# Expert stage: search on unscaled scores, the query scale and offset on ScalarE, lengths by TensorE

## The chip, the cores and the metric

The kernel runs on one core of a Trainium2 chip as a single launch. The metric is the device time of one execution in microseconds. Its engines are TensorE (PE; PEld is its weight load), VectorE (DVE), ScalarE (ACT), GpSimd (POOL) and SyncE (SP), each with an instruction stream of its own; they signal each other by semaphores. All of them work on SBUF, an on-chip memory of 128 partitions, and PSUM, whose eight banks take TensorE's results.

## The reference, cut to what matters

The model has a convolutional attention layer, a token attention layer and a layer of retrieved experts. Only the last one changes. For 2048 tokens and 8 heads it makes a query of 256 values, normalises it, splits it in two halves, divides each half by its length, and scores it against 256 normalised keys. The best 16 of each half are combined, the best 16 sums pick the experts.

```python
q = (hidden_states @ Wq.T + bq).reshape(b, s, H, QD)
mu = jnp.mean(q, axis=-1, keepdims=True)
var = jnp.mean((q - mu) ** 2, axis=-1, keepdims=True)
q = (q - mu) / jnp.sqrt(var + 1e-05) * ln_g + ln_b
q0, q1 = (q[..., :HALF], q[..., HALF:])
s0 = jnp.einsum('bshq,eq->bshe', _l2norm(q0), _l2norm(keys0))
s1 = jnp.einsum('bshq,eq->bshe', _l2norm(q1), _l2norm(keys1))
sc0, ix0 = jax.lax.top_k(s0, K)
sc1, ix1 = jax.lax.top_k(s1, K)
cs = (sc0[..., :, None] + sc1[..., None, :]).reshape(b, s, H, K * K)
ci = (ix0[..., :, None] + ix1[..., None, :]).reshape(b, s, H, K * K)
fs, pos = jax.lax.top_k(cs, K)
fi = jnp.take_along_axis(ci, pos, axis=-1)
w = jax.nn.softmax(fs, axis=-1)
inner = jnp.einsum('bsd,bshkd->bshk', hidden_states, expert_down[fi])
out = jnp.einsum('bshk,bshko->bso', jax.nn.gelu(inner, approximate=False) * w, expert_up[fi])
```

`_l2norm` divides by the root of the sum of squares, at least 1e-12. The sums of two places reach 510, so 512 experts are all that can be picked.

## The kernel before, in words

The expert stage goes through the tokens in 16 tiles of 128, tokens on the partitions. Each engine has a loop of its own whose body is `turn(i)`; a turn picks and applies the experts of tile i and prepares the scores of tile i + 1. The order on each engine is written out by hand, and semaphores that count tiles hold the engines together. There is no planner.

Preparing a tile t takes these steps. VectorE normalises the token rows (L1340); TensorE transposes them (`hidden`, L1849), ScalarE copies them out (L925), TensorE multiplies by the query weights into PSUM banks 0 to 3 (`queries`, L1857 for the offset, L1859). VectorE takes mean and variance of the 8 heads (`query_stats`, L1376 and L1379) and one over the root of the variance (`rsqrt`, L165 to L172: an addition, three instructions for a first guess on the bits, three rounds of three), then the shift (L1382). Every instruction of that chain is a `step`: VectorE waits for its own result before the next. ScalarE applies scale and shift on the way out of PSUM into QB (`normalise_queries`, L930, eight instructions). GpSimd multiplies QB by `ln_g` and adds `ln_b` (`affine`, L687 and L689, 128x2048 each). TensorE transposes the 16 halves (L1865), while ScalarE squares each half with a running sum (`squares`, L945, 16 instructions, the squares themselves thrown into QTS); then ScalarE copies the transposed queries to QTS (L949). VectorE turns the sums of squares into inverse lengths (`lengths`, 14 instructions on 16 columns, L165 to L172 and L1388). TensorE scores eight halves against the keys, twice (`scores`, L1872); both times ScalarE copies them to SC, each half multiplied by its inverse length (L964, eight instructions).

A turn on VectorE runs in this order: wait for the scores of tile i, L1340 for i + 1, then `best`: the top eight of each of 16 rows of scores (L1360), their places (L1365), those eight struck out (L1369), the top eight of the rest (L1360), `query_stats(i + 1)`, and their places (L1365). Then the places are cast to float (L1402), values and places of both halves are added in nine instructions (`sums_of_halves`, L1412), cast (L1420), searched (L1423 to L1429) and reduced by the maximum (L1433, L1434; `s_fs_ready` lets ScalarE take the exponential, L953). Then come `lengths(i + 1)`, the lookup of the experts' numbers (L1438 to L1454), the weights (L1457 to L1459), and, from TensorE's transposed copies of them (L1878, L1879), the one-hot patterns with which TensorE sums the weights by expert (L1463 to L1482, L1892).

A turn on ScalarE: `hidden`, `normalise_queries`, the previous tile's output (L937), a staged row (L940), `squares`, `exponentials` (L953, with a table load), `scores`, a share of the one-hot patterns (L970 to L976), and the gelu (L982, with a table load). A turn on TensorE: `hidden(i + 1)`, `queries(i + 1)`, `outputs(i - 1)` (L1900, L1902), `inner(i + 1)` (L1910), `scores(i + 1)`, `experts(i)`. For tile 0 the preparation stands ahead of the loops, with nothing beside it, and the last turn prepares nothing.

SyncE loads the stage's operands in one queue before it starts; `ln_g` and `ln_b` are written to all 128 partitions (1 KB rows). VectorE, TensorE and GpSimd wait for the whole group, the last of which is a table of 1 MB (`in_up`).

Of the kernel before, what the change touches and what calls it, by code (L numbers as in the profile page):

```python
# [21 lines left out]
ALU = mybir.AluOpType  # L22
# [140 lines left out]
def rsqrt(nc, step, y, var, eps, t, hv):  # L163

    step(nc.vector.tensor_scalar(y, var, eps, None, ALU.add))  # L165
    step(nc.vector.tensor_scalar(hv, y, -0.5, None, ALU.mult))
# [8 lines left out]
def build(nc, A, out):  # L175
    ctx = ExitStack()
    with ctx:
# [133 lines left out]
        LG = at(2048, 256)  # L311
        LB = at(2304, 256)
# [152 lines left out]
        s_qg_done = sem("qg_done")  # L465
        s_qn_ready = sem("qn_ready")
# [50 lines left out]
        def _(sp):  # L517
# [86 lines left out]
            for dst, name in ((LG, "f_ln_g"), (LB, "f_ln_b")):  # L604
                sp.dma_start(dst, A[name].partition_broadcast(P)).then_inc(s_d_in, 16)
# [13 lines left out]
        def _(pool):  # L619
# [61 lines left out]
            pool.wait_ge(s_d_in, 128)  # L681

            def affine(t):
                qb = QB.rearrange("p (h d) -> p h d", h=HEADS)
                wide = [P, HEADS, 2 * P]
                pool.wait_ge(s_qa_done, t + 1)
                nc.gpsimd.tensor_tensor(qb, qb, LG.unsqueeze(1).broadcast_to(wide), ALU.mult).then_inc(s_qg_done, 1)  # L687
                pool.wait_ge(s_qg_done, t + 1)
                nc.gpsimd.tensor_tensor(qb, qb, LB.unsqueeze(1).broadcast_to(wide), ALU.add).then_inc(s_qn_ready, 1)  # L689

            affine(0)
            with pool.Fori(0, TILES - 1) as i:
                affine(i + 1)


        @block.scalar
        def _(act):
# [229 lines left out]
            def normalise_queries(t):  # L927
                act.wait_ge(s_qs_ready, t + 1)
                for h in range(HEADS):
# [12 lines left out]
            def squares(t):  # L942
                act.wait_ge(s_qn_ready, t + 1)
                for n in range(2 * HEADS):
                    ins = nc.scalar.activation(QTS[:, n, :], QB[:, P * n:P * (n + 1)], ACT.Square, accum_out=sc[:, n:n + 1])  # L945
                ins.then_inc(s_sq_done, 1)
                act.wait_ge(s_sq_done, t + 1)
                act.wait_ge(s_qt_mm, t + 1)
                nc.scalar.copy(QTS.rearrange("p (n s) t -> p n (s t)", n=4), ps[:, 0:4, :]).then_inc(s_qt_out, 1)  # L949
# [5 lines left out]
            def scores(t, first=False):  # L955

                act.wait_ge(s_rn_ready, t + 1)
                if not first:
                    act.wait_ge(s_best_done, t)
                for r in range(2):  # L960
                    act.wait_ge(s_sc_mm, t * 2 + (r + 1))
                    for n in range(HEADS):
                        s = HEADS * r + n
                        ins = nc.scalar.activation(SC[:, s, :], ps[:, n // 2, PK * (n % 2):PK * (n % 2 + 1)], ACT.Copy, scale=sc[:, 16 + s:17 + s])  # L964
                    ins.then_inc(s_sc_out, 1)
# [18 lines left out]
            def turn(i, first=False, last=False):  # L984
# [7 lines left out]
                if not last:  # L992
                    squares(i + 1)
# [10 lines left out]
            normalise_queries(0)  # L1004
            squares(0)
# [10 lines left out]
        def _(dve):  # L1016
# [355 lines left out]
            def query_stats(t):  # L1372
# [8 lines left out]
                rsqrt(nc, step, sc[:, 96:104], mv[:, :, 1], EPS, sc[:, 104:112], sc[:, 112:120])  # L1381
                nc.vector.scalar_tensor_tensor(sc[:, 120:128], mv[:, :, 0], -1.0, sc[:, 96:104], ALU.mult, ALU.mult).then_inc(s_qs_ready, 1)  # L1382

            def lengths(t):

                dve.wait_ge(s_sq_done, t + 1)
                rsqrt(nc, step, sc[:, 16:32], sc[:, 0:16], 0.0, sc[:, 32:48], sc[:, 48:64])
                nc.vector.tensor_scalar(sc[:, 16:32], sc[:, 16:32], 1e12, None, ALU.min).then_inc(s_rn_ready, 1)  # L1388

            def turn(i, first=False, last=False):  # L1390
# [5 lines left out]
                def others():  # L1396
                    if not last:
                        query_stats(i + 1)

# [3 lines left out]
                dve.wait_ge(s_best_done, i + 1)  # L1403

# [31 lines left out]
                if not last:  # L1436
                    lengths(i + 1)
# [53 lines left out]
            query_stats(0)  # L1491
# [514 lines left out]
```

## Time and profile before

| what | value |
|---|---|
| time, median of 3 runs | 5224.32 us (5221.73 to 5226.63) |
| the profiled execution, its span | 5223.37 us, 5221.6 us |
| PE busy | 4256.2 us (82%) |
| DVE busy | 3830.2 us (73%) |
| ACT busy | 2517.3 us (48%) |
| POOL busy | 707.8 us (14%) |

The page cuts the span in 40 slices and gives the busy share of each in tenths:

```profile
PE   3999999999999999997699867898557565656563
DVE  7788888888888888886332313343759999999998
PEclk7999999999999999998799978998777776777675
```

A digit 9 is 90% or more, and PEclk is the TensorE clock that was granted, in tenths of full speed. The expert stage is the last quarter, from about 3770 us on. The page's busy times are sums over stages with different limits, so they say little of a change in one stage; that is read from the stage's own rows.

In the rows, a timeline's line gives the start and the duration in us, the engine, the line of the kernel, the operation, the tiles written and read with their shapes, how many instructions were merged (x), and in brackets the idle time of the engine ahead of it and what ended it.

### The profile page before, as it was taken

Reading aid. Unit: us, or ns where it says so; the run is one execution under the profiler, and the core shown is the slowest. Engines: PE = TensorE matmul, PEld = TensorE weight load, DVE = VectorE, ACT = ScalarE, POOL = GpSimd, SP = SyncE. Lnnn points to the kernel's source line nnn. Section 1 sums busy time; section 2 is a strip of 40 time slices with the busy share of each in tenths; the row PEclk is TensorE's granted clock in tenths of the full one; section 3 lists DMA queues with packets and bytes.
Section 4 is the critical chain, followed back from the end, with each engine's and each line's share of the span. In section 5 each row is a group of like instructions: output and inputs, shape, how many; then the busy total and the mean of one; then the engine's idle time right before and its main releaser. Section 6 shows DMA issues by size and latency. Waiting matters only on the chain.

```text
span 5221.6 us, 69372 instructions
## 1 busy us (share of the span) xinstructions
PE 4256.2 (82%) x22138; PEld 2535.4 (49%) x22144; DVE 3830.2 (73%) x7971; ACT 2517.3 (48%) x4120; POOL 707.8 (14%) x349
## 2 busy tenths in 40 slices
PE   3999999999999999997699867898557565656563
PEld 2555555555555555553278634454234344434443
DVE  7788888888888888886332313343759999999998
ACT  1677777777777777774211222333032324242322
POOL 1122222222222222220200000000110101010100
PEclk7999999999999999998799978998777776777675
DMA  1000000000000000000200000001000000000000
GB/s 41 2 3 3 2 2 3 2 2 3 3 3 2 3 2 2 3 3 30 76 1 1 9 0 17 19 13 51 21 0 3 4 3 4 3 4 3 4 3 6
DMA packets 39757, 46.37 MB, mean 9 GB/s; under 512 B 19640, under 2 KB 29115, under 8 KB 38335
## 3 DMA queue, kind: packets, MB, share of 16 engines
q1 hardware_dynamic: 38896, 44.16, 2.7%
q8 instruction: 46, 0.75, 0.1%
q14 instruction: 95, 0.78, 0.0%
q10 hardware_dynamic: 720, 0.68, 0.0%
HBM read 36.02 MB, written 8.80 MB: 9 GB/s over the span
## 4 chain that ended last, share of the span: by engine, by line
PE 64%; DVE 29%; issue 3%; ACT 3%; DMA 1%; DVEq 0%; POOL 0%; SPq 0%; ACTq 0%; POOLq 0%
PE psum L1578 12%; PE psum L1589 10%; PE psum L1580 9%; PE psum L1579 9%; DVE arena L1365 4%; PE psum L1744 3%; DVE arena L1360 3%; PE psum L1564 3%; PE psum L1665 2%; PE psum L1664 2%; PE psum L1666 2%; DVE arena L1482 2%; DVE arena L1369 2%; DVE arena L1412 2%; PE psum L1777 2%
## 5 line engine op out<-in xcount | busy, mean ns | idle before, releaser
L1112 DVE SCALAR_TENSOR_TENSOR h_parts<-psum,h_parts 128x1024 fp32r<-128x1024 f32 x1024 | 1206.1, 1220 | 345.8 <-ACT h_parts L748 345.8
L748 ACT ACTIVATE h_parts<-psum 128x1024 fp32r<-128x1024 f32 x1024 | 994.9, 1024 | 556.5 <-PE psum L1564 556.5
L1578 PE MATMUL psum<-h_parts,w_parts 128*128 128x512 f32 x2044 | 900.1, 440 | 2.5 <-DVE h_parts L1112 2.5
L1580 PE MATMUL psum<-h_parts,w_parts 128*128 128x512 f32 x2044 | 809.4, 396 | 0.0
L1579 PE MATMUL psum<-h_parts,w_parts 128*128 128x512 f32 x2044 | 800.6, 392 | 0.0
L1119 DVE TENSOR_SCALAR arena<-psum,vec 128x512 f32<-128x512 f32 x1024 | 740.5, 750 | 2.7 <-PE psum L1580 1.2
L647 POOL TENSOR_TENSOR arena<-arena 128x1024 bf16<-128x1024 bf16 x256 | 488.4, 1908 | 1873.7 <-PE psum L1564 1205.8
L754 ACT ACTIVATE arena<-psum,vec 128x512 f32<-128x512 f32 x1024 | 699.4, 691 | 5.9 <-PE psum L1580 2.6
L1578 PEld LDWEIGHTS psum<-h_parts,w_parts 128*128 128x128 f32 x2044 | 382.0, 187 | 612.2 <-issue 450.8
L1589 PE MATMUL psum<-arena 128*32 128x512 f32 x4096 | 545.5, 605 | 0.9 <-ACT arena L754 0.9
L1580 PEld LDWEIGHTS psum<-h_parts,w_parts 128*128 128x128 f32 x2044 | 383.7, 188 | 90.3
L1579 PEld LDWEIGHTS psum<-h_parts,w_parts 128*128 128x128 f32 x2044 | 385.6, 189 | 43.6
L930 ACT ACTIVATE arena<-psum,sc 128x256 f32<-128x256 f32 x128 | 60.1, 575 | 427.9 <-DVE sc L1382 427.9
L1872 PE MATMUL psum<-arena 128*128 128x256 f32 x512 | 184.7, 539 | 98.7 <-ACT arena L964 50.1
L1859 PE MATMUL psum<-arena 128*128 128x512 f32 x512 | 251.2, 637 | 0.0
L1865 PE MATMUL psum<-ident,arena 128*128 128x128 f32 x256 | 58.7, 424 | 219.2 <-POOL arena L689 219.2
L687 POOL TENSOR_TENSOR arena<-arena 128x2048 f32<-128x2048 f32 x16 | 72.1, 4508 | 1187.5 <-ACT arena L930 1187.5
L1664 PE MATMUL psum<-h_parts,w_high_parts 128*128 128x512 f32 x512 | 201.8, 394 | 25.7 <-DVE h_parts L1189 25.5
L1892 PE MATMUL psum<-arena 128*128 128x12 bf16 x2048 | 138.5, 208 | 90.7 <-DVE arena L1482 90.7
L1872 PEld LDWEIGHTS psum<-arena 128*128 128x128 f32 x512 | 141.2, 282 | 142.1 <-ACT arena L964 56.5
L1564 PE MATMUL psum<-arena 32*128 32x512 bf16 x2048 | 202.1, 385 | 2.7 <-ACT arena L741 2.7
L1365 DVE FIND_INDEX8 arena<-arena 128x8 uint32<-128x256 f32 x512 | 202.5, 419 | 0.0
(285 smaller groups left out, 5707.7 us busy)
## 6 DMA issues: line engine op xcount, KB each, us to landing
arena<-feature_parts SPq DMA_DIRECT2D x512, 2.2 KB
arena<-in_mlp_w SPq DMA_DIRECT2D x2, 4096.0 KB, 14.8
arena<-in_qkv_a SPq DMA_DIRECT2D x8, 768.0 KB, 4.4
arena<-in_x SPq DMA_DIRECT2D x4, 1024.0 KB, 9.9
position_bias<-arena SPq DMA_DIRECT2D x256, 16.0 KB
arena<-position_bias SPq DMA_DIRECT2D x8, 512.0 KB, 3.5
arena<-in_f_q_w SPq DMA_DIRECT2D x1, 4096.0 KB
out_x<-arena SPq DMA_DIRECT2D x16, 256.0 KB, 2.3
```

The source lines that it names most:

```text
L647: nc.gpsimd.tensor_tensor(FM[:, block % 2], fx, fy, ALU.add).then_inc(s_fm_done, 1)
L748: nc.scalar.activation(h1[:, g % 2, 0, two, :], ps[:, two, :], ACT.Relu).then_inc(s_hi_done, 1)
L754: nc.scalar.activation(H2[g % 2][:, n, :], ps[:, bank(4 * g + n), :], ACT.Relu, bias=v("b1")).then_inc(s_h2_act, 1)
L1112: nc.vector.scalar_tensor_tensor(h1[:, g % 2, 1, two, :], ps[:, two, :], 0.0, h1[:, g % 2, 0, two, :].bitcast(F32), ALU.max, ALU.subtract) ...
L1119: nc.vector.tensor_scalar(H2[g % 2][:, n, :], ps[:, bank(4 * g + n), :], v("b1"), 0.0, ALU.add, ALU.max).then_inc(s_h2_dve, 1)
L1365: ins = nc.vector.max_index(places(j, k), values(j, k), src(j))
L1564: ins = mm(ps[:, k, :], WZ[r, :], FM[r, g // 2 % 2, 16 * (g % 2):16 * (g % 2) + 16, :], start=True, stop=True)
L1578: mm(z, w1p[:, 0, :], hi, start=True, stop=False)
L1579: mm(z, w1p[:, 0, :], lo, start=False, stop=False)
L1580: mm(z, w1p[:, 1, :], hi, start=False, stop=True).then_inc(s_z2_done, 1)
L1589: ins = mm(ps[32 * k:32 * k + 32, 7, :], SEL[:, g, :], H2[g % 2][:, k, :], start=(g == 0), stop=(g == GROUPS - 1))
L1872: ins = mm(ps[:, n // 2, (n % 2) * PK:(n % 2 + 1) * PK], QTS[:, HEADS * r + n, :], KT[:, n % 2, :], start=True, stop=True)
```

## The change

- GpSimd no longer takes part in the stage. `ln_g` and `ln_b` are loaded as two columns of 128 partitions (by a strided load of single values), and applied by ScalarE behind the transpose, where the query's index runs over the partitions: two instructions with scale and bias per partition (`affine_and_squares`), in place of the copy L949.
- ScalarE then squares the transposed queries in one instruction into QB. TensorE sums the squares over the partitions: sixteen matmuls with one column of ones, into 16 columns of PSUM bank 7, between the two rounds of scores. ScalarE copies the 16 sums to `sc`.
- ScalarE copies the scores unscaled, one instruction for each eight halves. VectorE searches them so, as a positive factor on a row doesn't change its order, and multiplies the 16 found values of each half by the inverse length afterwards.
- The inverse lengths of tile i and the scales of tile i + 1 come from one chain of roots on 24 columns, between the two searches; `lengths` behind the exponentials goes. The last turn takes the lengths alone.
- New waits: VectorE on the copied sums and on its own inverse lengths; TensorE's `experts` on the copied sums; ScalarE on the sums of TensorE and on the previous inverse lengths.

```diff
@@ -163,6 +163,11 @@
 def rsqrt(nc, step, y, var, eps, t, hv):
 
     step(nc.vector.tensor_scalar(y, var, eps, None, ALU.add))
+    roots(nc, step, y, t, hv)
+
+
+def roots(nc, step, y, t, hv):
+
     step(nc.vector.tensor_scalar(hv, y, -0.5, None, ALU.mult))
     step(nc.vector.tensor_scalar(t.bitcast(I32), y.bitcast(I32), 1, None, ALU.arith_shift_right))
     step(nc.vector.tensor_scalar(y.bitcast(I32), t.bitcast(I32), -1.0, float(0x5F3759DF), ALU.mult, ALU.add))
...
         BQ = at(0, 2048)
-        LG = at(2048, 256)
-        LB = at(2304, 256)
+        LG = at(2048, 2)
+        LB = at(2304, 2)
         VI = at(2560, 512).rearrange("p (h v k) -> p h v k", h=HEADS, v=2)
...
-                sp.dma_start(dst, A[name].partition_broadcast(P)).then_inc(s_d_in, 16)
+                sp.dma_start(dst, A[name].rearrange("(a p) -> p a", p=P), allow_slow_non_contiguous=True).then_inc(s_d_in, 16)
             sp.dma_start(KRAW, A["keys"]).then_inc(s_d_in, 16)
...
             nc.gpsimd.memset(ONES, 1.0).then_inc(s_bq_zero, 1)
-            pool.wait_ge(s_d_in, 128)
-
-            def affine(t):
-                qb = QB.rearrange("p (h d) -> p h d", h=HEADS)
-                wide = [P, HEADS, 2 * P]
-                pool.wait_ge(s_qa_done, t + 1)
-                nc.gpsimd.tensor_tensor(qb, qb, LG.unsqueeze(1).broadcast_to(wide), ALU.mult).then_inc(s_qg_done, 1)
-                pool.wait_ge(s_qg_done, t + 1)
-                nc.gpsimd.tensor_tensor(qb, qb, LB.unsqueeze(1).broadcast_to(wide), ALU.add).then_inc(s_qn_ready, 1)
-
-            affine(0)
-            with pool.Fori(0, TILES - 1) as i:
-                affine(i + 1)
-
 
         @block.scalar
         def _(act):
...
 
-            def normalise_queries(t):
+            def normalise_queries(t, first=False):
                 act.wait_ge(s_qs_ready, t + 1)
+                if not first:
+                    act.wait_ge(s_len_mm, t)
                 for h in range(HEADS):
                     ins = nc.scalar.activation(QB[:, 2 * P * h:2 * P * (h + 1)], ps[:, h // 2, 2 * P * (h % 2):2 * P * (h % 2 + 1)], ACT.Identity,
                                                scale=sc[:, 96 + h:97 + h], bias=sc[:, 120 + h:121 + h])
...
 
-            def squares(t):
-                act.wait_ge(s_qn_ready, t + 1)
-                for n in range(2 * HEADS):
-                    ins = nc.scalar.activation(QTS[:, n, :], QB[:, P * n:P * (n + 1)], ACT.Square, accum_out=sc[:, n:n + 1])
-                ins.then_inc(s_sq_done, 1)
-                act.wait_ge(s_sq_done, t + 1)
+            def affine_and_squares(t):
                 act.wait_ge(s_qt_mm, t + 1)
-                nc.scalar.copy(QTS.rearrange("p (n s) t -> p n (s t)", n=4), ps[:, 0:4, :]).then_inc(s_qt_out, 1)
+                turned = ps[:, 0:4, :].rearrange("p b (h a t) -> p a (b h) t", h=2, a=2)
+                for a in range(2):
+                    nc.scalar.activation(QTS.rearrange("p (h a) t -> p a h t", a=2)[:, a], turned[:, a], ACT.Identity,
+                                         scale=LG[:, a:a + 1], bias=LB[:, a:a + 1]).then_inc(s_qt_out, 1)
+                act.wait_ge(s_qt_out, t * 2 + 2)
+                nc.scalar.activation(QB.rearrange("p (n t) -> p n t", n=2 * HEADS), QTS, ACT.Square).then_inc(s_sq_done, 1)
 
             def exponentials(i):
...
 
-                act.wait_ge(s_rn_ready, t + 1)
                 if not first:
                     act.wait_ge(s_best_done, t)
                 for r in range(2):
                     act.wait_ge(s_sc_mm, t * 2 + (r + 1))
-                    for n in range(HEADS):
-                        s = HEADS * r + n
-                        ins = nc.scalar.activation(SC[:, s, :], ps[:, n // 2, PK * (n % 2):PK * (n % 2 + 1)], ACT.Copy, scale=sc[:, 16 + s:17 + s])
-                    ins.then_inc(s_sc_out, 1)
+                    nc.scalar.copy(SC[:, HEADS * r:HEADS * (r + 1), :], ps[:, 0:4, :].rearrange("p b (n e) -> p (b n) e", n=2)).then_inc(s_sc_out, 1)
+                    if r == 0:
+                        act.wait_ge(s_len_mm, t + 1)
+                        if not first:
+                            act.wait_ge(s_rn_ready, t)
+                        nc.scalar.copy(sc[:, 48:64], ps[:, 7, 0:2 * HEADS]).then_inc(s_len_out, 1)
 
             def one_hot(i):
 
...
                 step(ins)
-                rsqrt(nc, step, sc[:, 96:104], mv[:, :, 1], EPS, sc[:, 104:112], sc[:, 112:120])
+                return nc.vector.tensor_scalar(sc[:, 96:104], mv[:, :, 1], EPS, None, ALU.add)
+
+            def shifts():
                 nc.vector.scalar_tensor_tensor(sc[:, 120:128], mv[:, :, 0], -1.0, sc[:, 96:104], ALU.mult, ALU.mult).then_inc(s_qs_ready, 1)
 
-            def lengths(t):
-
-                dve.wait_ge(s_sq_done, t + 1)
-                rsqrt(nc, step, sc[:, 16:32], sc[:, 0:16], 0.0, sc[:, 32:48], sc[:, 48:64])
-                nc.vector.tensor_scalar(sc[:, 16:32], sc[:, 16:32], 1e12, None, ALU.min).then_inc(s_rn_ready, 1)
+            def inverse_lengths():
+                nc.vector.tensor_scalar(sc[:, 104:120], sc[:, 104:120], 1e12, None, ALU.min).then_inc(s_rn_ready, 1)
 
             def turn(i, first=False, last=False):
 
@@ -1394,13 +1387,25 @@
                     normalise(i + 1)
 
                 def others():
-                    if not last:
+                    if last:
+                        dve.wait_ge(s_len_out, i + 1)
+                        rsqrt(nc, step, sc[:, 104:120], sc[:, 48:64], 0.0, sc[:, 0:16], sc[:, 24:40])
+                    else:
                         query_stats(i + 1)
+                        dve.wait_ge(s_len_out, i + 1)
+                        step(nc.vector.tensor_copy(sc[:, 104:120], sc[:, 48:64]))
+                        roots(nc, step, sc[:, 96:120], sc[:, 0:24], sc[:, 24:48])
+                        shifts()
+                    inverse_lengths()
 
                 best(H8, lambda j, k: VI[:, j // 2, 0, TOPK * (j % 2) + k:TOPK * (j % 2) + k + 8], lambda j: SC[:, j, :],
                      lambda j, k: IX[:, TOPK * j + k:TOPK * j + k + 8], others)
                 nc.vector.tensor_copy(VI[:, :, 1, :], IX.rearrange("p (h k) -> p h k", h=HEADS)).then_inc(s_best_done, 1)
                 dve.wait_ge(s_best_done, i + 1)
+                dve.wait_ge(s_rn_ready, i + 1)
+                found = VI[:, :, 0, :].rearrange("p h (a k) -> p h a k", a=2)
+                scale = sc[:, 104:120].rearrange("p (h a) -> p h a", a=2).unsqueeze(3).broadcast_to([P, HEADS, 2, TOPK])
+                step(nc.vector.tensor_tensor(found, found, scale, ALU.mult))
 
                 def sums_of_halves(n, dst):
 
...
@@ -1433,8 +1438,6 @@
                 step(nc.vector.tensor_copy(sc[:, 64:72], FS2[:, 0, :, 0]))
                 nc.vector.tensor_tensor(FS2, FS2, sc[:, 64:72].unsqueeze(1).unsqueeze(3).broadcast_to(wide), ALU.subtract).then_inc(s_fs_ready, 1)
 
-                if not last:
-                    lengths(i + 1)
                 step(nc.vector.tensor_copy(POS2, POS.rearrange("p a h k -> p a (h k)").unsqueeze(3).broadcast_to([P, 2, HEADS * FIRST, 2])))
                 for n, cand in enumerate((CAND1, CAND)):
                     wide = [P, HEADS * FIRST, cand // 2, 2]
...
 
-            query_stats(0)
-            lengths(0)
+            step(query_stats(0))
+            roots(nc, step, sc[:, 96:104], sc[:, 0:8], sc[:, 24:32])
+            shifts()
             turn(0, first=True)
             with step.loop(TILES - 1, 1) as i:
...
             def scores(t):
-                pe.wait_ge(s_qn_ready, t + 1)
+                pe.wait_ge(s_qa_done, t + 1)
                 for n in range(2 * HEADS):
                     ins = nc.tensor.transpose(ps[:, n // 4, (n % 4) * P:(n % 4 + 1) * P], QB[:, n * P:(n + 1) * P], ident[:, :])
                 ins.then_inc(s_qt_mm, 1)
-                pe.wait_ge(s_qt_out, t + 1)
+                pe.wait_ge(s_qt_out, t * 2 + 2)
                 for r in range(2):
                     if r:
+                        pe.wait_ge(s_sq_done, t + 1)
+                        for n in range(2 * HEADS):
+                            ins = mm(ps[:, 7, n:n + 1], QB[:, n * P:(n + 1) * P], ONES[:, 0:1], start=True, stop=True)
+                        ins.then_inc(s_len_mm, 1)
                         pe.wait_ge(s_sc_out, t * 2 + 1)
                     for n in range(HEADS):
                         ins = mm(ps[:, n // 2, (n % 2) * PK:(n % 2 + 1) * PK], QTS[:, HEADS * r + n, :], KT[:, n % 2, :], start=True, stop=True)
                     ins.then_inc(s_sc_mm, 1)
 
-            def experts(i, first=False):
+            def experts(i, first=False, last=False):
                 pe.wait_ge(s_wt_ready, i + 1)
+                if not last:
+                    pe.wait_ge(s_len_out, i + 2)
                 for n in range(3):
                     nc.tensor.transpose(ps[:, 4, n * P:(n + 1) * P], PICK[:, n, :], ident[:, :])
                 nc.tensor.transpose(ps[:, 7, 0:P], PICK[:, 1, :], ident[:, :]).then_inc(s_wt_mm, 1)
```

## Rows read from the trace of the kernel before

**Rows 1.** Busy time per engine, from the first search to the end: stretch, length.

```profile
3844.00:5222.00 1378.00, 822.77 (x4612) 588.41 (x4612) 1269.61 (x4547) 439.86 (x1255) 135.04 (x30) 0.71 0.01 4
```

**Rows 2.** VectorE lines: duration min/median/max ns; then groups: busy us, mean ns.

```profile
L1402 DVE CAST arena<-arena x16: 293/2174/2180, 3880.9 to 5171.8; 128x256 f32<-128x256 uint32 x16
...
L1412 DVE TENSOR_TENSOR arena<-arena 128x128 f32<-128x128 f32 x42 | 67.1, 1597 | 0.5
...
L1412 DVE TENSOR_TENSOR arena<-arena 128x256 f32<-128x256 f32 x14 | 5.8, 414 | 0.0
```

**Rows 3.** Timeline of VectorE, one turn: start us, duration us.

```profile
4387.04 2.75 DVE L1376 BATCH_NORM_STATS2 bnst<-psum 128x6 f32<-128x256 f32 x8
...
4390.49 0.17 DVE L165 TENSOR_SCALAR sc<-mv 128x8 f32<-128x8 f32 x1
...
4393.13 0.17 DVE L1382 SCALAR_TENSOR_TENSOR sc<-mv,sc 128x8 f32<-128x8 f32 x1
...
4399.64 2.17 DVE L1402 CAST arena<-arena 128x256 f32<-128x256 uint32 x1
...
4408.07 0.54 DVE L1420 CAST arena<-arena 128x160 f16<-128x160 f32 x2
...
4415.16 0.17 DVE L165 TENSOR_SCALAR sc<-sc 128x16 f32<-128x16 f32 x1
...
4417.95 0.29 DVE L1438 CAST arena<-arena 128x256 f16<-128x256 uint32 x1
...
4430.31 0.29 DVE L1459 TENSOR_TENSOR arena<-arena,sc 128x128 f32<-128x128 f32 x1
...
4449.86 0.55 DVE L1340 TENSOR_SCALAR arena<-arena 128x512 f32 x1 [2.51 <-issue]
```

**Rows 4.** Timeline of GpSimd, the same turn.

```profile
4397.16 4.50 POOL L687 TENSOR_TENSOR arena<-arena 128x2048 f32<-128x2048 f32 x1 [77.53 <-ACT arena L930]
4401.74 4.49 POOL L689 TENSOR_TENSOR arena<-arena 128x2048 f32<-128x2048 f32 x1
```

**Rows 5.** Timeline of VectorE, the last turn.

```profile
5171.81 0.29 DVE L1402 CAST arena<-arena 128x256 f32<-128x256 uint32 x1
...
5174.11 0.54 DVE L1420 CAST arena<-arena 128x160 f16<-128x160 f32 x2
```

**Rows 6.** Timeline of ScalarE, the turn of rows 3.

```profile
4393.33 3.76 ACT L930 ACTIVATE arena<-psum,sc 128x256 f32<-128x256 f32 x8 [28.08 <-DVE sc L1382]
...
4411.09 1.87 ACT L949 COPY arena<-psum 128x2048 f32<-128x2048 f32 x1
4412.97 1.28 ACT L953 ACT_TABLE_LOAD   x1
```

**Rows 7.** Timeline of TensorE, the turn of rows 3.

```profile
4365.37 2.07 PE L1857 MATMUL psum<-arena 128*128 128x512 f32 x2 [0.75 <-ACT arena L925]
...
4381.25 3.60 PE L1859 MATMUL psum<-arena 128*128 128x512 f32 x8
...
4389.15 3.74 PE L1910 MATMUL psum<-arena 128*128 128x128 f32 x32
4406.29 3.67 PE L1865 MATMUL psum<-ident,arena 128*128 128x128 f32 x16 [13.40 <-POOL arena L689]
4413.00 5.41 PE L1872 MATMUL psum<-arena 128*128 128x256 f32 x16 [3.04 <-ACT arena L949]
4421.53 6.68 PE L1872 MATMUL psum<-arena 128*128 128x256 f32 x16 [3.12 <-ACT arena L964]
```

**Rows 8.** Where the queries start; behind POOL stands the granted clock.

```profile
4363.00:4368.00 5.00, 3.74 (x7) 1.89 (x8) 5.00 (x16) 0.59 (x1) 0.00 (x0) 0.50 0.01 2
```

**Rows 9.** Timeline of the first tile, ahead of the loop.

```profile
3806.16 3.75 ACT L930 ACTIVATE arena<-psum,sc 128x256 f32<-128x256 f32 x8 [6.88 <-DVE sc L1382]
...
3844.24 0.55 DVE L1340 TENSOR_SCALAR arena<-arena 128x512 f32<-128x512 f32 x1 [17.37 <-ACT arena L964]
```

**Rows 10.** DMA issues: KB each, us from issue to landing.

```profile
arena<-gate SPq DMA_DIRECT2D x1, 8.0 KB, 2.8
```

More of the change, by code:

```diff
@@ L464, in build @@
         s_qa_done = sem("qa_done")
-        s_qg_done = sem("qg_done")
-        s_qn_ready = sem("qn_ready")
+        s_len_mm = sem("len_mm")
+        s_len_out = sem("len_out")
         s_rn_ready = sem("rn_ready")
@@ L992, in turn @@
                 if not last:
-                    squares(i + 1)
+                    affine_and_squares(i + 1)
                 exponentials(i)
@@ L1003, in _ @@
             nc.scalar.copy(KT.rearrange("p a e -> p (a e)"), ps[:, 7, :]).then_inc(s_kt_out, 1)
-            normalise_queries(0)
-            squares(0)
+            normalise_queries(0, first=True)
+            affine_and_squares(0)
             scores(0, first=True)
@@ L1922, in turn @@
                     scores(i + 1)
-                experts(i, first)
+                experts(i, first, last)
             hidden(0)
```

## The prediction

> **What bounds the kernel now.** I read the busy times by slice first: TensorE is near full for the first two thirds of the program, but in the expert stage, its last quarter, VectorE is. The stretch from the first search to the end has VectorE busy 1269.6 of 1378.0 us, TensorE 822.8, ScalarE 439.9, GpSimd 135.0 [rows 1]. The change touches only this stage, so I next followed one turn of its 16 on VectorE [rows 2, 3]. The reader is to see that VectorE runs from instruction to instruction, and that a few of them last far longer than their size explains. The only long gap, ahead of L1340, is 2.51 us at the loop's turn [rows 3], which waits for nothing that the profile shows, and stays. So the price of the change is what it does to VectorE's own row of work, plus what it makes VectorE wait for.
>
> **The stretch to look at** is L1402 and L1412. L1402 casts 128x256 and takes 2174 ns in the median, but 293 at least; the 128x128 form of L1412 averages 1597 ns, nearly four times its 128x256 form with 414 [rows 2]. In the turn shown, L1402 to L1420 lasts 4399.64 to 4408.07, 8.43 us [rows 3]; in the last turn the same ten instructions last 5171.81 to 5174.11, 2.30 us [rows 5]. What differs is GpSimd: in the turn shown it runs its multiply 4397.16 to 4401.66 and its addition 4401.74 to 4406.23 [rows 4], and in the last turn it runs nothing, as there is no next tile. The cast ends 0.15 us after the multiply ends. The addition then covers the first of the nine sums. So GpSimd's 9 us of work hold VectorE for 8.43 - 2.30 = 6.13 us in every turn but the last.
>
> The Trainium skill (SBUF — State Buffer, Who interferes with whom) has it that a VectorE instruction with two SBUF inputs, or a cast in a two-port mode, and a GpSimd instruction that reads SBUF exclude each other for the length of a whole instruction, and that ScalarE and TensorE wait for no one. The trace bears the first half out, with 2174 against 293 ns; by the second, which no row here shows by itself, moving the work to ScalarE would cost VectorE nothing.
>
> **Part by part, VectorE, turns 0 to 14** (15 turns, each preparing the next tile):
> 1. lengths() goes from behind L1434: 14 instructions, from L165 at 4415.16 to L1438 at 4417.95, so 2.79 us [rows 3].
> 2. GpSimd's affine goes: 6.13 us as above [rows 3 to 5].
> 3. The chain of roots grows from 8 to 24 columns and has a copy ahead and a minimum behind. Now 13 steps stand between 4390.49 and 4393.13, 0.203 us each; lengths() with 16 columns has 2.79/14 with one short step, about 0.208 [rows 3]. I take 0.215 for 24 columns. New: the addition of epsilon isn't waited for (0.1), copy and 12 steps 13 x 0.21 = 2.75, shift and minimum 0.2, together 3.05 against 2.72 up to the next search. Costs 0.33 us, between 0.2 and 0.5.
> 4. The found values are multiplied by their scale: one 128x256 f32 multiply with a broadcast operand. The nearest row is L1412's 128x256 form, 414 ns [rows 2], with 0.04 for the wait on itself 0.45. Between 0.30 (the cast of the same size unhindered) and 0.6.
> The waits that VectorE gains are met when it comes to them: the lengths of tile i leave ScalarE before the second half of the scores of i, for which VectorE waits at the head of turn i anyway; s_rn_ready is its own, 30 instructions earlier.
> Sum: 2.79 + 6.13 - 0.33 - 0.45 = 8.14 us a turn, 122.1 us in 15 turns.
> In turn 15 nothing goes and there was no stall: it gets 13 steps of 16 columns (2.7), the minimum and the multiply: +3.2 us.
>
> **Is the rest ready earlier too?** VectorE's 8.14 us count only if nobody else is late. Take the old turn's times. The search is unchanged up to 4390.49, and the queries end at 4381.25 + 3.60 = 4384.85 [rows 7], 2.19 us before VectorE reads them at 4387.04 [rows 3]; this slack stays. Then, new: ScalarE normalises from about 4393.5, 3.76 us, to 4397.3 [rows 6]. TensorE turns QB at once, 3.67 us as in L1865 [rows 7], to 4401.1, where it waited for GpSimd until 4406.29. ScalarE scales and offsets in two passes of half L949's size (1.87 us for 128x2048 [rows 6]), 1.0 us each, to 4403.2; Square, as long as L949, to 4405.1; the table load of 1.28 us [rows 6] to 4406.4. VectorE has the differences for the exponential ready at a moment F, now 4415.16 (L165, the instruction behind L1434). New: the cast starts at 4399.64 + 0.33, L1420 follows 2.30 + 0.45 behind it, and F lies 7.09 behind L1420 as now (4408.07 to 4415.16) [rows 3]: 4409.8. So ScalarE waits for it with 3.4 us to spare. First half of the scores on TensorE: 4403.3 plus 5.41 [rows 7] = 4408.7. Then the sixteen one-column matmuls of the lengths, which no row shows. An f32 matmul stands in the trace as two records; with 128 columns these follow each other at 3.74/32 = 0.117 us (L1910, full clock) or 3.67/16 = 0.23 (L1865, at the low one) [rows 7]. 32 of them take 3.7 to 7.4 us; I take 3.7, as TensorE comes to them from eight matmuls without a pause: 4412.4. ScalarE copies the first scores in one instruction of L949's size, 1.87 us, from F + 0.35 to 4412.1. The second half runs 5.41 to 6.68 us [rows 7] from 4412.5, to 4419.2 at the latest. VectorE needs TensorE next at the weights, F + 12.36 + 0.3 = 4422.5 (L1438 to L1459 as now [rows 3]). Spare: 3.3 us. With the lengths at 7.4 and the first half too at 6.68, TensorE comes at 4424.1: 1.6 us late, 24 us in 15 turns. That is the bound upwards; below, nothing can be gained here, since VectorE waits for nothing.
>
> **Ahead of the loop** everything is in series. From the normalising at 3806.16 to VectorE's start at 3844.24 [rows 9] it now takes 38.1 us. New: 3.75 + transposes 3.67 + two passes 2.0 + first scores 5.4 + lengths 3.7 + second scores 6.0 + copy 1.87, and 0.1 at each of seven hand-overs: 27.1. GpSimd's 9 us, half the scaling and the chain of squares go. Gain 11 us, between 6.8 (lengths 7.4 and half clock) and 13.5.
>
> The two loads of the query scale and offset become strided. The Trainium skill (DMA: Bandwidth & Descriptors, Rules for kernel authors) says of a strided last dimension that it becomes one descriptor per element and should be rearranged; that speaks against the change, by 256 descriptors a load. The trace has a load of 2048 single values, the gate, which landed after 2.8 us [rows 10]. The two loads stand in one queue ahead of 2 MB for which the stage waits, and rows of 1 KB that were written to all 128 partitions go. I count nothing, with 0 to 5.6 us (twice 2.8) for the range.
>
> **Sum.** -122.1 + 3.2 - 11 = -129.9 us. The profiled execution took 5223.37 us (its span is 5221.6), 0.95 under the median of 5224.32. 5223.4 - 129.9 = 5093.5, and against the median about 5094.5. I say 5095. The forecast's own ends: all small terms at their best (8.4 a turn, 13.5 ahead, 3.0 at the end) give 5086; TensorE 1.6 us late, 6.8 ahead and 5.6 for the loads give about 5129.
>
> **Rivals.**
> B. GpSimd isn't what holds VectorE (the reading of the found values, say, is slow by itself), so only lengths() goes: 2.01 us a turn, 30 in 15 turns, with the head and the end -38: 5186. For it: it is what busy times alone suggest. Against it: the last turn with the same instructions, 2.30 us [rows 5].
> C. TensorE becomes the bound by the lengths. If a record of one column takes as long as one of L1872 at the low clock (6.68/16 = 0.42 us), 32 take 13.4 us, the scores end at 4428.8, 6.3 us after VectorE wants the weights: 94 us come back, 5189. For it: sixteen weight loads of f32 with nothing to hide them. Against: L1910's 0.117.
> D. Slower than before: TensorE's clock. The queries start at a granted 0.50 (1.2 GHz) [rows 8]; their first two records take 2.07 us, the last eight, at full clock, 3.60, 0.45 each [rows 7]. If the new spacing of TensorE's work left all 40 at 1.2 GHz, they would take 40 x 0.9 = 36 us from 4365.37, to 4401.4 instead of 4384.85: 16.5 later, 2.19 of them covered, 14.3 a turn, +215: 5310. It decides from 8.14 + 2.19 = 10.3 us of delay on. Against: what TensorE does between the weights and the queries is unchanged.
>
> **How the numbers follow.** Forecast 0.85 (5086 to 5129), B 0.05, C 0.07 (with delays between, from 5130 on), D 0.03. The range for eight in ten is 5084 to 5132: the forecast's ends, and 2 to 3 us for the spread of the runs. A measurement tells some 0.2% (10 us) from no change; A to C are all beyond it. Faster 0.96, same 0.01, slower 0.03.
>
> **What would show it.** In the changed kernel, L1402's successor should take 0.29 us in every turn, none of the sums of halves more than 0.42, and the cast of positions should follow L1434 directly. GpSimd should be idle in the stage. The multiply of found values shows its own price. The prediction is wrong if the first instruction that reads the turned weights (L1463's successor) waits longer for TensorE than now: then C holds, and fifteen times the difference comes back. If the statistics wait for the queries, D holds.

## The result: 3% faster, and 17 us under the range

| kernel | median of its runs | lowest to highest |
|---|---|---|
| before | 5225.48 us | 5221.73 to 5226.84 |
| after | 5066.7 us | 5059.94 to 5070.08 |

The ratio is 0.9696, with a 95% interval of 0.9679 to 0.9712. Forecast were 5095 us and a range of 5084 to 5132: the direction was right, the size wasn't, and the time lies outside. The profiled execution took 5070.08 us, with a span of 5068.2.

Where the time went in both traces. A turn starts with the normalising of the token rows (L1340 before, L1334 after); the last turn has none and is taken from its first maximum to its last addition (L1489 before, L1492 after). Behind that lie 11.85 us before and 11.25 after.

| stretch | before, us | after, us | difference | predicted |
|---|---|---|---|---|
| span's start to the first normalising | 3772.90 | 3779.05 | +6.2 | 0 |
| to the start of turn 0 | 71.34 | 60.95 | -10.4 | -11 |
| turn 0 | 84.28 | 75.86 | -8.4 | -8.14 |
| turns 1 to 13, each | 86.85 | 76.41 | -10.44 | -8.14 |
| turn 14 | 84.19 | 76.49 | -7.7 | -8.14 |
| the last turn | 67.95 | 71.19 | +3.24 | +3.2 |

Turns 1 to 13 gained 2.3 us more than the sum each; turns 0 and 14 lie within 0.5 of it. What was missed is in VectorE's table of waits over the stage (line, what it waited for, us in total, times, longest). Before:

```profile
DVE arena L1340 <- issue: 31.4, 13, 2.7
DVE arena L1475 <- PE psum L1892: 17.4, 20, 1.1
DVE arena L1340 <- ACT arena L964: 17.4, 1, 17.4
DVE arena L1463 <- PE psum L1879: 15.1, 16, 1.2
```

After:

```profile
DVE arena L1334 <- ACT arena L954: 27.4, 1, 27.4
DVE arena L1466 <- PE psum L1889: 18.1, 16, 1.2
DVE arena L1478 <- PE psum L1902: 17.5, 21, 1.1
```

The row that ended on "issue" (VectorE stood idle and waited for nothing that the profile shows), 13 gaps and 31.4 us, is gone. It is the 2.51 us that stand ahead of L1340 in [rows 3], which the prediction read and left where it was. The rows that end on ScalarE (ACT) are the chain ahead of the loop, once. The wait for the turned weights (L1463 before, L1466 after) is 3.0 us longer in all, 0.19 a turn: it lasts as long as TensorE's four transposes of them need, 0.75 us in eight turns of before and in two of after, 1.21 in most of the others.

A second view shows the same stretch from another side: the DMA queues between 3900 and 4900 us (queue, what it carries, packets, MB, share of the 16 engines' time). Before:

```profile
q14 instruction: 57, 0.47, 0.2%
```

After:

```profile
q14 instruction: 3, 0.02, 0.0%
```

A queue that carries instructions was used all through the loop, some five packets a turn, and now is not.

The timeline of VectorE in one turn of after (start, duration), to be held against [rows 3]:

```profile
4374.47 0.54 DVE L1334 TENSOR_SCALAR arena<-arena 128x512 f32 x1
...
4402.06 0.17 DVE L1375 TENSOR_SCALAR sc<-mv 128x8 f32<-128x8 f32 x1
4402.14 0.17 DVE L1396 COPY sc<-sc 128x16 f32<-128x16 f32 x1
...
4405.09 0.08 DVE L1359 MATCH_VALUE_LOAD arena<-arena 128x8 f32 x1
...
4411.53 0.29 DVE L1403 CAST arena<-arena 128x256 f32<-128x256 uint32 x1
4411.86 0.42 DVE L1408 TENSOR_TENSOR arena<-arena,sc 128x256 f32<-128x256 f32 x1
4412.31 1.94 DVE L1417 TENSOR_TENSOR arena<-arena 128x128 f32<-128x128 f32 x9
4414.29 0.54 DVE L1425 CAST arena<-arena 128x160 f16<-128x160 f32 x2
...
4421.16 0.29 DVE L1439 TENSOR_TENSOR arena<-arena,sc 128x128 f32<-128x128 f32 x1
4421.37 0.29 DVE L1441 CAST arena<-arena 128x256 f16<-128x256 uint32 x1
...
4450.96 0.54 DVE L1334 TENSOR_SCALAR arena<-arena 128x512 f32 x1
```

L1334 now has no bracket: nothing is idle ahead of it. The cast and the sums, 8.43 us before, take 4411.53 to 4414.29, 2.76 with the new multiply in them. The cast of positions (L1441) follows the maximum directly. TensorE and ScalarE in that turn:

```profile
4409.02 2.80 PE L1869 MATMUL psum<-ident,arena 128*128 128x128 f32 x16 [3.68 <-ACT arena L923]
4414.21 6.68 PE L1880 MATMUL psum<-arena 128*128 128x256 f32 x16 [2.39 <-ACT arena L939]
4420.73 4.15 PE L1876 MATMUL psum<-arena 128*128 128x1 f32 x32
4424.74 6.53 PE L1880 MATMUL psum<-arena 128*128 128x256 f32 x16
4434.08 0.90 PE L1888 MATMUL psum<-ident,arena 128*128 128x128 f32 x3 [2.81 <-DVE arena L1462]
```

```profile
4411.86 2.30 ACT L939 ACTIVATE arena<-psum,arena 128x1024 f32<-128x1024 f32 x2 [1.89 <-PE psum L1869]
4414.19 1.91 ACT L942 ACTIVATE arena<-arena 128x2048 f32<-128x2048 f32 x1
```

The last row of TensorE decides rival C: it had finished the scores and waited 2.81 us for VectorE's weights (L1462), 4.4 on average over the 15 turns that prepare a tile (2.8 to 6.8). TensorE isn't late.

### The profile page after: what moved, and what is told of

Its sections match the earlier page's. It is cut to its first block, busy times and chain, and to the rows that moved or that the text cites. A ratio compares the mean times of both kernels' runs of the same rounds, so it can differ in the third digit from the quotient of the medians.

```text
span 5068.2 us, 69496 instructions
## 1 busy us (share of the span) xinstructions
PE 4314.7 (85%) x22650; PEld 2596.8 (51%) x22656; DVE 3713.7 (73%) x7807; ACT 2441.3 (48%) x3432; POOL 563.6 (11%) x317
## 4 chain that ended last, share of the span: by engine, by line
PE 66%; DVE 27%; issue 3%; ACT 3%; DMA 1%; DVEq 0%; SPq 0%; ACTq 0%; POOLq 0%; POOL 0%
PE psum L1582 12%; PE psum L1593 10%; PE psum L1584 9%; PE psum L1583 9%; DVE arena L1359 4%; PE psum L1748 3%; DVE arena L1354 3%; PE psum L1568 3%; PE psum L1668 2%; PE psum L1669 2%; PE psum L1670 2%; DVE arena L1485 2%; DVE arena L1363 2%; PE psum L1781 2%; PE psum L1725 1%
## 5 line engine op out<-in xcount | busy, mean ns | idle before, releaser
L1668 PE MATMUL psum<-h_parts,w_high_parts 128*128 128x512 f32 x512 | 203.0, 397 | 25.0 <-DVE h_parts L1183 24.7
L1257 DVE TENSOR_REDUCE sc<-psum 128x1 f32<-128x256 f32 (+5 forms) x128 | 80.8, 673 | 166.6 <-PE psum L1781 166.5
L1669 PE MATMUL psum<-h_parts,w_high_parts 128*128 128x512 f32 x512 | 202.8, 396 | 0.0
L1670 PE MATMUL psum<-h_parts,w_low_parts 128*128 128x512 f32 x512 | 201.9, 394 | 0.0
```

Source lines behind the costliest of these rows:

```text
L1668: mm(z, whi, xhi, start=start, stop=False)
```

## The experiments

Two questions: what the gap of 2.4 us is, and whether the 8 us of the sum came from where the prediction put them. Each expectation names its own theories; their letters are not those of the prediction's rivals.

For the gap: in the compiled program VectorE's loop is 305 instructions before, at places 1758 to 2062 of its stream, and 295 after, at 1732 to 2026. So the change made the loop shorter and also put it somewhere else. To tell these apart, idle steps on VectorE were put ahead of the loop, where they run once.

**After, pushed down by 36 places** (1769 to 2063).

```diff
+            for _ in range(36):
+                step(nc.vector.tensor_copy(sc[:, 80:81], v("one")))
             turn(0, first=True)
```

> The changed kernel with 36 idle steps on VectorE (one-element copies) ahead of its loop over the tiles, put where VectorE waits 27 us for the first scores, so they cost nothing by themselves; nothing within the loop is touched. Theory A (place): the gap of 2.4 us at VectorE's turn back, 13 times before and gone after, depends on where the loop's 295 instructions lie in the program; before they were numbers 1758 to 2062, after 1732 to 2026, here 1769 to 2063. The Trainium skill (Runtime: NRT & Kernel Launch, Instruction fetch mechanics) has blocks of 256 instructions, two of which are held at a time; by it a loop that touches three blocks must fetch the first again at each turn back. A expects the gap back, 13 x 2.4 = 31 us, about 5098. Theory B (length): the gap depends on the loop's length alone, 305 before and 295 after; 5067. Theory C: the gap was a wait for GpSimd or for lengths(); 5067.

5107.16 us (5104.84 to 5111.37), ratio 0.9773 [0.9757, 0.979]: 40 us more than after, with the loop itself unchanged. Its table of waits has the old gap again and a second, smaller one; a timeline of one turn shows both, and the instruction queue, of the page's part 3, is back at the level of before:

```profile
DVE arena L1334 <- issue: 31.9, 13, 2.6
...
DVE arena L1354 <- issue: 7.8, 13, 0.7
```

```profile
4464.34 0.55 DVE L1334 TENSOR_SCALAR arena<-arena 128x512 f32 x1 [2.58 <-issue]
4464.80 0.74 DVE L1354 MAX8 arena<-arena 128x8 f32<-128x256 f32 x2
4466.12 4.67 DVE L1354 MAX8 arena<-arena 128x8 f32<-128x256 f32 x14 [0.57 <-issue]
```

```profile
q14 instruction: 93, 0.76, 0.0%
```

31.9 + 7.8 = 39.7, which is the 40. The steps themselves cost nothing: they lie in VectorE's wait ahead of turn 0, 27.4 us in after and 20.9 here. The loop has the same 295 instructions, so its place does it.

**After, pushed down by 90 places** (1823 to 2117): the same edit with 90.

> The changed kernel with 90 such idle steps ahead of the loop, which then lies at 1823 to 2117; the steps take 18 us of the 27 that VectorE waits there. Theory A: two blocks again, so no gap and 5067, although the loop lies later than in the run with 36. If any later place brings the gap back, or the idle steps themselves cost, 5098 or more. B and C: 5067.

5066.57 us (5063.18 to 5068.3), ratio 0.9691 [0.9675, 0.9707]: as fast as after with none. There is no gap, the instruction queue has its 28 packets again, and the steps have shortened the wait ahead of turn 0 from 27.4 to 11.0 us. More steps cost less than fewer.

```profile
DVE arena L1334 <- ACT arena L954: 11.0, 1, 11.0
```

```profile
q14 instruction: 28, 0.23, 0.0%
```

**Before, pushed down by 50 places** (1809 to 2113, still 305 instructions).

```diff
+            for _ in range(50):
+                step(nc.vector.tensor_copy(sc[:, 80:81], v("one")))
             lengths(0)
```

> The kernel before with 50 idle steps on VectorE ahead of its loop, between the statistics of tile 0 and its lengths, where VectorE waits 17.9 us; the steps take 10. Its loop of 305 instructions moves from 1758 to 1809. Theory A: two blocks instead of three, the 13 gaps of 2.4 us go, 5225 - 31 = 5194. Theory B (length) and C (a wait for what the change removed): the gaps stay, 5225.

5195.06 us (5192.3 to 5197.82), ratio 0.9941 [0.9924, 0.9957]: 33 us faster than before on the same chip, by 50 idle instructions more. L1340 no longer waits for issue, while L1402 has its 2175 ns and turn 0, which never had the gap, its 84.26 us (84.28 before). The queue:

```profile
q14 instruction: 30, 0.25, 0.0%
```

**After with 14 steps more in every turn**, which makes the loop a little longer than that of before, 309 instructions, at 1812 to 2120.

```diff
+                for _ in range(0 if last else 14):
+                    step(nc.vector.tensor_scalar(sc[:, 80:94], sc[:, 80:94], 1.0, None, ALU.mult))
...
+            for _ in range(64):
+                step(nc.vector.tensor_copy(sc[:, 80:81], v("one")))
```

> The changed kernel with lengths() put back as time alone: 14 idle steps of 14 columns behind L1439 in each turn but the last; 64 more ahead of the loop, beside VectorE's wait, put it at 1812 to 2120, within two blocks. Prediction's step 1 (2.79 us a turn on VectorE's path): 15 x 0.207 x 14 = 43 us, 5110, and no gap at the turn back although the loop has 309 instructions, more than before (theory A). By theory B (length) the gaps come back as well: 5141. If TensorE or ScalarE paced the turn: 5067.

5112.18 us (5108.93 to 5114.84), ratio 0.9778 [0.9762, 0.9795]. No wait for issue is in its table. The 64 steps lie in the wait ahead of turn 0 again (10.6 us left), so the 14 cost 45.5 us in 15 turns, 3.0 a turn; lengths() was 14 such steps, priced at 2.79. This loop is the longest of all and has no gap: length alone doesn't make it.

**Before without GpSimd's work.** The query scale and offset are left out: GpSimd's two instructions are made one column wide and keep their places and semaphores.

```diff
-nc.gpsimd.tensor_tensor(qb, qb, LG.unsqueeze(1).broadcast_to(wide), ALU.mult)
+nc.gpsimd.tensor_tensor(sc[:, 81:82], v("one"), v("one"), ALU.mult)
...
-nc.gpsimd.tensor_tensor(qb, qb, LB.unsqueeze(1).broadcast_to(wide), ALU.add)
+nc.gpsimd.tensor_tensor(sc[:, 81:82], v("one"), v("one"), ALU.mult)
```

> The kernel before, with GpSimd's two instructions on 128x2048 made instructions of one column elsewhere, so the query scale and offset are left out of the computation; all waits and VectorE's program stay as they are. If GpSimd's work holds VectorE: L1402 falls from 2.17 to 0.29 us in every turn and the nine sums from 6.18 to 1.94, 15 x 6.13 = 92 us, and 9 us go from the series ahead of the loop: 5225 - 101 = 5124; the gap of 2.4 us at the turn back stays, as the loop lies where it lay (theory A), and stays by length too (B). If GpSimd causes that gap as well (C): 5093. If it does not hold VectorE: 5216, the 9 us alone.

5125.8 us (5122.24 to 5127.43), ratio 0.9807 [0.9791, 0.9824]: 102 us less than before on the same chip, 8.6 of them ahead of the loop (62.75 us to turn 0 for 71.34). The line that took 2174 ns in [rows 2] (duration min/median/max), and the wait of the loop's turn:

```profile
L1402 DVE CAST arena<-arena x16: 293/294/295, 3869.8 to 5070.8; 128x256 f32<-128x256 uint32 x16
```

```profile
DVE arena L1340 <- issue: 31.8, 13, 2.6
```

The cast is quick in all turns, turns 1 to 13 take 80.86 us for 86.85, and the gap stays: the two effects are separate, and rival B falls.

**After with GpSimd's work put back**, a multiply and an addition of 128x2048 on memory that nobody reads any more, started when they were before.

```diff
+            def beside(t):
+                wide = [P, HEADS, 2 * P]
+                pool.wait_ge(s_qa_done, t + 1)
+                nc.gpsimd.tensor_tensor(spare, by, by[:, 0:1].broadcast_to(wide), ALU.mult)
...
+                nc.gpsimd.tensor_tensor(spare, read, by[:, 1:2].broadcast_to(wide), ALU.add)
```

> The changed kernel with GpSimd doing as much as it did before, a multiply and an addition of 128x2048 a tile, at the same moment (when the queries are normalised), but on two dead buffers, so that nobody waits for it and it waits for nobody else. Theory (GpSimd's reading holds VectorE by the shared memory port alone): L1403 and the instructions behind it are held as L1402 and L1412 were, 6.1 us in 15 turns: 5067 + 92 = 5159. The Trainium skill (SBUF, Who interferes with whom) says so of casts and of instructions with two inputs in SBUF. Rival (what held VectorE was the work on the queries themselves, QB and its semaphores): 5067.

5152.77 us (5147.06 to 5156.85), ratio 0.9854 [0.9838, 0.9871]: 86 us of the 159 come back, by work that no other engine waits for. One turn on GpSimd, VectorE and ScalarE:

```profile
4446.41 4.41 POOL L693 TENSOR_TENSOR h_parts<-h_parts 128x2048 fp32r<-128x2048 f32 x1 [73.32 <-ACT arena L938]
4450.90 4.53 POOL L695 TENSOR_TENSOR h_parts<-h_parts 128x2048 fp32r<-128x2048 f32 x1
```

```profile
4448.90 2.07 DVE L1418 CAST arena<-arena 128x256 f32<-128x256 uint32 x1
4451.01 4.70 DVE L1423 TENSOR_TENSOR arena<-arena,sc 128x256 f32<-128x256 f32 x1
```

```profile
4449.91 2.30 ACT L954 ACTIVATE arena<-psum,arena 128x1024 f32<-128x1024 f32 x2 [2.58 <-PE psum L1884]
4452.24 1.91 ACT L957 ACTIVATE arena<-arena 128x2048 f32<-128x2048 f32 x1
```

The cast ends 0.15 us after GpSimd's multiply, and the new multiply 0.28 after its addition: 2.07 and 4.70 us where after has 0.29 and 0.42, 6.06 a turn or 91 in 15, of which 86 are seen. ScalarE's two passes and its square lie beside GpSimd too and take 2.30 and 1.91 us, to the digit those of after. By the Trainium skill (SBUF — State Buffer, Who interferes with whom) VectorE and GpSimd lock each other out of a shared pair of ports and ScalarE waits for no one; the trace agrees for VectorE, held for 2.07 and 4.70 us, and for ScalarE, which isn't held. That GpSimd would wait for VectorE no run here shows: its two instructions take 4.41 and 4.53 us, 4.50 and 4.49 in [rows 4].

**After with the lengths' matmuls issued three times**, to find out how much TensorE had to spare.

```diff
-                        for n in range(2 * HEADS):
+                        for n in [*range(2 * HEADS)] * 3:
```

> The changed kernel with the sixteen one-column matmuls of the lengths issued three times over. They take 3.63 to 4.82 us a turn in its trace, so TensorE gets 7.3 to 9.6 us more in each of 15 turns; at the weights it now waits 2.8 to 6.8 us for VectorE, 4.5 in the mean. If that wait is all the cover there is: late by 2.2 to 6 us, some 3.3 in the mean, 50 us: 5117. If the lengths were on the path already, 15 x 7.9 = 118 us: 5185. If other cover hides them: 5067.

5211.3 us (5206.14 to 5216.77), ratio 0.9974 [0.9962, 0.9985]: 145 us more than after, and above each of the figures expected. VectorE pays most of it at the turned weights, and 11 us ahead of the loop (71.92 us to turn 0 for 60.95), where everything is in series:

```profile
DVE arena L1466 <- PE psum L1889: 144.4, 16, 10.9
```

TensorE in one turn, and the stretch in windows of 5 us (stretch, length, busy PE, PEld, DVE, ACT, POOL, then the granted clock):

```profile
4408.34 15.99 PE L1876 MATMUL psum<-arena 128*128 128x1 f32 x96
4424.19 6.72 PE L1880 MATMUL psum<-arena 128*128 128x256 f32 x16
```

```profile
4409.00:4414.00 5.00, 5.00 (x44) 5.00 (x43) 4.86 (x8) 2.06 (x2) 0.00 (x0) 0.92 0.00 0
4414.00:4419.00 5.00, 5.00 (x25) 5.00 (x25) 4.97 (x3) 0.00 (x0) 0.00 (x0) 0.50 0.00 0
```

The clock fell to 1.2 GHz while TensorE was busy all the time, with nothing but these matmuls. In the first window 44 records fit, 0.114 us each; in the second 25, 0.2 each. So the added records aren't to be had at the price of the first. Over the 15 turns that prepare a tile the 96 records take 15.9 to 18.4 us, 17.1 in the mean, where the 32 of after take 4.0: TensorE has 13.1 us more to do, not 8.0. Less the 4.4 that it had to spare that is 8.7; the wait grew by (144.4 - 18.1)/15 = 8.4 us a turn.

**After with the experts' numbers turned early.** VectorE makes the experts' numbers before the weights' sum and division, but TensorE turned all together, so VectorE waited for it at L1466, 1.1 us a turn. Here TensorE turns the numbers when they are ready, and the weights, into another bank, when those are; VectorE uses the numbers first. ScalarE, which makes a share of the one-hot patterns, also starts from the early transposes.

```diff
-                nc.vector.scalar_tensor_tensor(PICK[:, 2, :], PICK[:, 1, :], -float(EL), FIF, ALU.mult, ALU.add)
+                nc.vector.scalar_tensor_tensor(PICK[:, 2, :], PICK[:, 1, :], -float(EL), FIF, ALU.mult, ALU.add).then_inc(s_pk_ready, 1)
...
+                dve.wait_ge(s_pk_mm, i + 1)
+                nc.vector.tensor_copy(EHI, ehi)
...
-                pe.wait_ge(s_wt_ready, i + 1)
+                pe.wait_ge(s_pk_ready, i + 1)
...
+                pe.wait_ge(s_wt_ready, i + 1)
+                nc.tensor.transpose(ps[:, 0, 0:P], PICK[:, 0, :], ident[:, :]).then_inc(s_wt_mm, 1)
```

> A try at a faster one: the two rows of expert numbers are transposed as soon as they are known, ahead of the weights, and their use on VectorE (the cast and the comparison, 0.2 and 0.7 us) comes ahead of the weights' too; the weights go to another bank. VectorE waits 1.1 us in each of 16 turns for these transposes (L1466, 18.1 us in all). If 0.9 us of it is covered: 14 us, 5053. If the wait merely moves behind the weights, as the transpose of the weights alone takes as long: 5067.

5044.73 us (5042.93 to 5046.39), ratio 0.965 [0.9634, 0.9667]: faster than both kernels, by 22 us against after. The wait at the turned copies (now L1468) has shrunk from 18.1 us to a rest, and the wait for the sums is as it was:

```profile
DVE arena L1481 <- PE psum L1909: 17.5, 21, 1.1
DVE arena L1468 <- PE psum L1892: 1.4, 6, 0.2
```

That is 16.7 us of the 24.5 between the two profiled executions; this one also came to the stage 4.6 us sooner. What the 3.2 left are wasn't looked into.

## Why the prediction missed

**The step that failed** is the sentence on the 2.51 us ahead of L1340, that it "waits for nothing that the profile shows, and stays". The reading was true and the conclusion wasn't: this gap, which ended on issue, was not a fixed price of the loop. It went, 31.4 us in 13 turns, and with it the time left the range: with 31.4 the median would be 5098.1, 3 us from the forecast. Taken out of the measured difference of the profiled executions, 153.3, it leaves 121.9; without the 6.2 us by which after came later to the stage, 128. The run of before with 50 steps, which has no gap either, says the same: from its 5195.06 us to 5066.7 are 128. The sum had 129.9.

A second reading was too strong, and cost nothing here: that below the sum "nothing can be gained here, since VectorE waits for nothing". In before VectorE waited 15.1 us for TensorE at the turned weights (L1463) and 17.4 at the sums of the weights (L1475); the run with the early numbers got 16.7 us back at the first of the two places.

What the gap is. Over ten kernels, with the place of VectorE's loop and the instruction queue's packets in the whole run:

| kernel | loop at | length | gap | packets |
|---|---|---|---|---|
| before; without GpSimd's work | 1758 to 2062 | 305 | yes | 95; 95 |
| after + 36 | 1769 to 2063 | 295 | yes | 93 |
| after | 1732 to 2026 | 295 | no | 28 |
| after + 90 | 1823 to 2117 | 295 | no | 28 |
| before + 50 | 1809 to 2113 | 305 | no | 30 |
| after + 14 steps a turn | 1812 to 2120 | 309 | no | 28 |

With GpSimd's work put back, with three times the lengths and with the early numbers, the loop stays within a few places of after's, there are 27 to 29 packets, and there is no gap. The queue's row doesn't say whose instructions it carries; but in three of these runs nothing was changed but VectorE's idle steps, and gap and packets came and went together. So VectorE waits at the loop's turn where its instructions are fetched again in every turn, and whether they are is decided by the place at which the loop happens to lie.

The Trainium skill (Runtime: NRT & Kernel Launch, Instruction fetch mechanics) has it that most engines keep two blocks of 256 instructions and that a taken branch whose target is in neither waits for a DMA. By that figure 1792 and 2048 are cuts, the three kernels with a gap lie over both and need three blocks, and every other loop lies over one; the trace agrees in all ten kernels. Read beside the queue's row of before, this sentence would have asked for the loop's place in both programs, which the diff alone doesn't show.

**Part by part.**
1. lengths() behind the exponentials is gone: L1441 starts 0.21 us after L1439, and 14 idle steps in their place cost 3.0 us a turn, for the 2.79 taken out.
2. GpSimd's hold was right in cause and size: the cast and the sums without the new multiply take 2.76 - 0.45 = 2.31 us, where 2.30 was foreseen; putting the work back costs 86 us; taking it from before alone gives 102, of which 8.6 lie ahead of the loop, where VectorE waits for it.
3. The chain on 24 columns, from L1375 to the next search, takes 4405.09 - 4402.06 = 3.03 us against 3.05.
4. The multiply of found values: 4411.86 to 4412.31, 0.45 us as forecast.

Work saved per turn is 10.44 - 2.4 = 8.04 instead of 8.14, the 0.19 us of longer wait at L1466 in it. The last turn gave +3.24 for +3.2, the head -10.4 for -11: its lengths took 4.83 us for 3.7, two passes on ScalarE 2.30 for 2.0. VectorE's wait for the last of the stage's loads (`in_up`) grew from 5.74 to 6.21 us, so at most 0.5 of the 5.6 us allowed for the strided loads came.

**The rivals.** B, GpSimd not the cause, fell with the two runs on its work. C, TensorE bound by the lengths, didn't come, at 3.6 to 4.8 us a turn. The sign that the prediction named for it, a longer wait at the turned weights, did show, with 0.19 us a turn, but not for C's reason: TensorE stood waiting for the weights in every turn, and only its four transposes lasted longer. The run with three times as many lengths shows that C stood nearer than a spare of 2.8 to 6.8 us suggests, as more of these matmuls are paid at the low clock. D, the queries at 1.2 GHz, didn't come: the last eight queries take 3.60 us in after as in [rows 7].

**What stays open.** The 6.2 us ahead of the stage, where no code differs: 6.0 of them stand already when the query weights are loaded (3624.9 us before, 3630.9 after), ahead of all that the change touches. Over the ten profiled executions the stage begins between 3770.4 and 3782.3 us, those with before's code at 3770.4 to 3772.9, those with after's at 3770.7 to 3782.3; what makes it was not looked for. And no view shows what the second gap of the run with 36 steps, ahead of the third maximum of the turn, is held by.

## What to carry to other kernels

A gap that ends on "issue" at a loop's first instruction is a term of the sum: look at the instruction queue's packets over the loop, and count where the loop lies in the engine's program, before and after. Any edit that adds or drops instructions ahead of a loop can win or lose such a gap in every turn, so a difference of 0.6 to 0.8% after a small edit (33 and 40 us here) is no verdict on the edit until the loop has been shifted by a few dozen idle instructions. For the rest, an instruction that takes several times its bare duration beside another engine's, and not in a turn where that engine is idle, gave its price to within 0.01 us.

## What the runs showed of the hardware

- Fifty idle instructions ahead of a loop of 305 made the kernel 33 us faster, and 36 ahead of a loop of 295 made one 40 us slower.
- TensorE's granted clock can fall while the engine is full: in after too it was 0.84 in one window and 0.50 in the next, with TensorE busy 5.00 of 5.00 us in both, the sixteen one-column products between two rounds of scores lying there:

```profile
4419.00:4424.00 5.00, 5.00 (x35) 4.66 (x33) 4.86 (x24) 2.06 (x2) 0.00 (x0) 0.84 0.00 0
4424.00:4429.00 5.00, 5.00 (x15) 4.19 (x15) 4.93 (x5) 0.17 (x1) 0.00 (x0) 0.50 0.00 0
```

- One f32 record of a single column costs 0.114 us at a granted 0.92 (44 in 5 us, in the run with three times the lengths), about as much as one of 128 columns in [rows 7], 0.117. Here the price isn't in the columns.
